# Routed experts: Silu on ScalarE and a product with the routing weight straight from PSUM

### What is the reference?

```python
h = jax.nn.silu((jnp.einsum('td,edh->teh', xf, w1) + b1) * (jnp.einsum('td,edh->teh', xf, w3) + b3))
oe = jnp.einsum('teh,ehd->ted', h, w2) + b2
y = jnp.einsum('te,ted->td', rw, oe)      # rw: softmax scores of the two chosen experts, else 0
z = _expert(xf, sw1, sb1, sw3, sb3, sw2, sb2)   # a shared expert of the same form
return (y + z).reshape(shape)
```

### What was edited?

ScalarE computes Silu of the product in one activation instead of tanh of half of it; the one-hot matrix holds 1.0 instead of 0.5. VectorE's step hi multiplies the silu by the routing weight, which it reads from the PSUM bank of wb; that bank is free again once hi is done. ScalarE's copies wc and GpSimd's products wg are gone, and there are three silu buffers where there were two of tanh. The lists of steps of gpsimd, scalar, tensor and vector are new throughout, in all layers; sync's is not.

```diff
-    FIRSTS, BOTHS, TANHS, COPIES, WEIGHED, HIDDENS = 2, 3, 2, 2, 2, 3
+    FIRSTS, BOTHS, SILUS, HIDDENS = 2, 3, 3, 3
...
-            link(pool.memset(one_hot0, 0.5))
+            link(pool.memset(one_hot0, 1.0))
...
-        if name == "wg":
-
-            at = CHUNKS * g + n
-            rows = slice(0, size[n])
-            pool.wait_ge(both_ready, at + 1)
-            pool.wait_ge(w_copied, at + 1)
-            wait_past(pool, hidden_ready, g, CHUNKS, n + 1 - WEIGHED)
-            pool.tensor_tensor(weighed[rows, at % WEIGHED, :], both[rows, at % BOTHS, :], w_sb[rows, at % COPIES, :],
-                               ALU.mult).then_inc(weighed_ready, 1)
-            pool.wait_ge(weighed_ready, at + 1)
...
         if name == "th":
             act.wait_ge(both_ready, at + 1)
-            wait_past(act, hidden_ready, g, CHUNKS, n + 1 - TANHS)
-            act.activation(tanh[rows, at % TANHS, :], both[rows, at % BOTHS, :], ACT.Tanh, scale=0.5).then_inc(tanh_ready, 1)
-        if name == "wc":
-            act.wait_ge(wb_done, at + 1)
-            wait_past(act, weighed_ready, g, CHUNKS, n + 1 - COPIES)
-            act.copy(w_sb[rows, at % COPIES, :], c.banks.at("m", "wb", n, g)[rows, :]).then_inc(w_copied, 1)
+            wait_past(act, hidden_ready, g, CHUNKS, n + 1 - SILUS)
+            act.activation(silu[rows, at % SILUS, :], both[rows, at % BOTHS, :], ACT.Silu).then_inc(silu_ready, 1)
...
-            ps = c.banks.claim(pe, "m", name, n, g, w_copied, at + 1)
+            ps = c.banks.claim(pe, "m", name, n, g, hidden_ready, at + 1)
...
         if name == "bo":
             dve.wait_ge(up_done[1], at + 1)
             dve.wait_ge(first_ready, at + 1)
-            wait_past(dve, tanh_ready, g, CHUNKS, n + 1 - BOTHS)
-            wait_past(dve, weighed_ready, g, CHUNKS, n + 1 - BOTHS)
+            wait_past(dve, silu_ready, g, CHUNKS, n + 1 - BOTHS)
...
         if name == "hi":
 
-            dve.wait_ge(tanh_ready, at + 1)
-            dve.wait_ge(weighed_ready, at + 1)
+            dve.wait_ge(silu_ready, at + 1)
+            dve.wait_ge(wb_done, at + 1)
             wait_past(dve, down_done, g, CHUNKS, n + 1 - HIDDENS)
-            dve.scalar_tensor_tensor(out=hidden[rows, at % HIDDENS, :], in0=tanh[rows, at % TANHS, :], scalar=1.0,
-                                     in1=weighed[rows, at % WEIGHED, :], op0=ALU.add, op1=ALU.mult)\
-               .then_inc(hidden_ready, 1)
+            dve.tensor_tensor(hidden[rows, at % HIDDENS, :], silu[rows, at % SILUS, :],
+                              c.banks.at("m", "wb", n, g)[rows, :], ALU.mult).then_inc(hidden_ready, 1)
```

Of the orders, two stretches of scalar's list (before, with `le` the router's Exp of group 1) and the same stretches after:

```diff
-        m0.wc3 m0.wc4 m0.wc5 m1.xt m0.th3 m0.th4 m0.th5 m0.wc6 m0.wc7 m0.fi8 m0.th6 m0.fi9 m1.le m0.th7 m0.th8 m0.wc8
-        m0.fi10 m0.wc9 m0.fi11 m0.wc10 m0.th9 m0.th10 m0.wc11 m0.wc12 m0.fi12 m0.th11 m0.th12 m0.y m1.fi0 m1.fi1
...
+        m0.fi1 m0.fi2 m0.fi3 g1.ont g1.y m0.th0 m0.wt m0.fi4 m0.fi5 m0.th1 m0.th2 m0.th3 m0.fi6 m0.fi7 m0.fi8 m0.th4
+        m0.th5 m0.th6 m0.fi9 m1.xt m0.fi10 m0.fi11 m0.th7 m0.th8 m0.th9 m1.le m0.fi12 m0.th10 m0.th11 s0.set m0.th12
```

More of the change, by code:

```diff
@@ L31 @@
     "gpsimd": """
[L32 to L36, removed]
@@ L37 @@
-    "scalar": """
[L38 to L41, removed]
-        m0.wc3 m0.wc4 m0.wc5 m1.xt m0.th3 m0.th4 m0.th5 m0.wc6 m0.wc7 m0.fi8 m0.th6 m0.fi9 m1.le m0.th7 m0.th8 m0.wc8
-        m0.fi10 m0.wc9 m0.fi11 m0.wc10 m0.th9 m0.th10 m0.wc11 m0.wc12 m0.fi12 m0.th11 m0.th12 m0.y m1.fi0 m1.fi1
[L44 to L51, removed]
@@ L52 @@
-    "tensor": """
[L53 to L87, removed]
@@ new lines @@
+        x0.set g0.set g0.ni g0.own0 g1.ni g0.own1 g0.qs g1.qs m0.set g0.to0 g0.to1 g0.no m0.ni g1.to0 g1.to1 g1.no
+        s0.set0 s0.set1 m1.ni s0.set2 s0.set3 s0.set4 s0.set5 s0.set6 m0.no s0.ni s0.kr s0.ks s0.mx0 m1.no s1.ni
+        s0.mx1 s1.kr s1.ks s0.mx2 s0.mx3 s1.mx0 s1.mx1 s1.mx2 s1.mx3 s0.no c0.ni s1.no c1.ni c0.no c1.no""",
+    "scalar": """
+        g0.xt g0.vf0 g0.vf1 g0.q g1.xt g0.ln g0.k g1.q g0.ga g0.G0 g0.G1 g0.kt g1.vf0 g0.D g1.k g1.vf1 g0.st0 g1.ln
+        g0.H g1.ga g0.eL0 g0.eL1 g1.G0 g1.G1 g0.eL2 g0.eL3 g0.pt0 g0.pt1 g0.pt2 g0.st1 g1.kt g1.D g0.pt3 g1.H g0.ont
+        g1.eL0 g1.eL1 g1.st0 g1.st1 g1.eL2 g1.eL3 g0.y g1.pt0 g1.pt1 g1.pt2 g1.pt3 m0.set c0.set m0.xt m0.le m0.fi0
+        m0.fi1 m0.fi2 m0.fi3 g1.ont g1.y m0.th0 m0.wt m0.fi4 m0.fi5 m0.th1 m0.th2 m0.th3 m0.fi6 m0.fi7 m0.fi8 m0.th4
+        m0.th5 m0.th6 m0.fi9 m1.xt m0.fi10 m0.fi11 m0.th7 m0.th8 m0.th9 m1.le m0.fi12 m0.th10 m0.th11 s0.set m0.th12
+        m0.y m1.fi0 m1.wt m1.fi1 m1.fi2 m1.th0 m1.th1 s0.xt s0.k s0.q s0.kp s0.qp m1.fi3 m1.th2 m1.fi4 m1.th3 m1.fi5
+        m1.fi6 m1.fi7 m1.th4 m1.th5 m1.th6 m1.fi8 m1.fi9 m1.fi10 m1.th7 m1.th8 m1.th9 m1.fi11 m1.fi12 m1.th10 m1.th11
+        m1.th12 m1.y s0.b0 s0.b1 s0.b2 s0.b3 s0.b4 s1.xt s1.q s1.k s1.qp s1.kp s0.b5 s0.b6 s0.b7 s0.b8 s0.b9 s0.b10
+        s0.b11 s0.o0 s0.b12 s0.b13 s0.b14 s0.b15 s0.b16 s0.b17 s0.b18 s0.b19 s0.b20 s0.b21 s0.b22 s0.b23 s0.o1 s0.b24
+        s0.b25 s0.b26 s0.b27 s0.b28 s0.o2 s0.b29 s0.b30 s0.b31 s1.b0 s1.b1 s1.b2 s1.b3 s0.o3 s1.b4 s1.b5 s1.b6 s1.b7
+        s1.b8 s1.b9 s1.b10 s1.b11 s1.b12 s0.at s1.b13 s1.o0 s1.b14 s1.b15 s1.b16 s1.b17 s1.b18 s1.b19 s1.b20 s1.b21
+        s1.b22 s1.o1 s1.b23 s1.b24 s1.b25 s1.b26 s1.b27 s1.b28 s1.b29 s1.b30 s1.b31 s1.o2 s1.o3 c0.xt s1.at c0.k c0.sq
+        c0.r c1.xt c1.k c1.sq c1.r""",
```

83 lines of the change are left out of this document (58 added, 25 removed).

### What does the profiler show before the change?

One profiled execution on the slowest core, in us unless ns is written; L12 is line 12 of the kernel. 1 busy time (PEld: TensorE's weight loads), 2 busy tenths in 40 slices (PEclk: granted clock), 3 DMA queues, 4 the chain that ended last, 5 costly groups with the idle time before them and its releaser, 6 DMA issues.

```text
span 340.9 us, 5366 instructions; the slowest of 8 cores (336.7 to 340.9 us)
## 1 busy us (share of the span) xinstructions
PE 292.2 (86%) x1817; PEld 160.1 (47%) x1826; DVE 246.4 (72%) x634; ACT 170.9 (50%) x266; POOL 109.4 (32%) x115
## 2 busy tenths in 40 slices
...
DMA packets 15306, 11.54 MB, mean 34 GB/s; under 512 B 5610, under 2 KB 14653, under 8 KB 14704
## 3 DMA queue, kind: packets, MB, share of 16 engines
...
## 4 chain that ended last, share of the span: by engine, by line
PE 52%; DVE 16%; DMA 10%; issue 7%; POOL 6%; ACT 6%; SPq 2%; DVEq 0%; POOLq 0%; ACTq 0%
PE psum L1054 7%; PE psum L1040 7%; DMA sa_k_rows<-parts_scratch 7%; PE psum L1024 6%; POOL me_weighed L618 3%; DVE sa_maxima L1110 3%; PE psum L1471 3%; PE psum L690 2%; PE psum L1447 2%; DVE me_both L778 2%; PE psum L1481 2%; PE psum L1456 2%; PE psum L1491 2%; PE psum L293 2%; PE psum L710 2%
## 5 line engine op out<-in xcount | busy, mean ns | idle before, releaser
L1110 DVE TENSOR_REDUCE sa_maxima<-psum 128x1 f32<-128x512 f32 x128 | 79.7, 679 | 16.6 <-PE psum L1024 16.4
L984 ACT ACTIVATE sa_probs<-psum 128x1024 f32<-128x1024 f32 x64 | 61.3, 1026 | 32.4 <-PE psum L1040 32.3
L690 PE MATMUL psum<-me_xn_t,weights_up 128*128 128x512 f32 (+1 forms) x104 | 52.0, 615 | 1.6 <-DVE me_both L778 1.6
L1024 PE MATMUL psum<-sa_k_rows,sa_q_rows 125*128 125x512 bf16 x128 | 40.5, 404 | 8.4 <-DMA sa_k_rows<-parts_scratch 8.2
L618 POOL TENSOR_TENSOR me_weighed<-me_both,me_w_sb 128x512 f32<-128x512 f32 (+1 forms) x26 | 35.5, 1364 | 33.9 <-ACT me_w_sb L651 21.3
L1040 PE MATMUL psum<-sa_q_rows,sa_k_rows 128*128 128x512 bf16 x119 | 35.9, 399 | 6.0 <-DMA sa_q_rows<-max_scratch 3.1
L1054 PE MATMUL psum<-sa_probs,sa_v_one 128*32 128x512 f32 x256 | 32.2, 616 | 0.1
L786 DVE SCALAR_TENSOR_TENSOR me_hidden<-me_tanh,me_weighed 128x512 f32<-128x512 f32 (+1 forms) x26 | 21.1, 826 | 14.1 <-issue 7.4
L710 PE MATMUL psum<-weights_down,me_hidden 128*128 128x128 f32 (+1 forms) x208 | 27.3, 280 | 2.1 <-DVE me_hidden L786 2.0
L710 PEld LDWEIGHTS psum<-weights_down,me_hidden 128*128 128x128 f32 (+1 forms) x208 | 25.1, 191 | 7.0 <-DVE me_hidden L786 3.3
L1024 PEld LDWEIGHTS psum<-sa_k_rows,sa_q_rows 125*128 125x128 bf16 x128 | 12.1, 100 | 33.5 <-DMA sa_k_rows<-parts_scratch 8.8
...
## 6 DMA issues: line engine op xcount, KB each, us to landing
...
weights_bias_qk<-in_L_attn_b_qkv SPq DMA_DIRECT2D x16, 0.1 KB, 1.8
```

The costliest lines, as they stand in the source:

```text
L690: pe.matmul(ps[0:size[n], :], up[k][:, n * P:n * P + size[n]], xn_t[:, g % 2, :], start=True, stop=True)\
L984: act.activation(probs[:, unit % UNITS, n % 4, :, :], c.banks.pair_at("s", "b", n, g), ACT.Exp)\
L1024: pe.matmul(claim(), q_rows[half % SLOTS][0:MAX_ROW, h % HALF, j * P:(j + 1) * P], k_rows[half % SLOTS][0:MAX_ROW, h % HALF, :], start=Tru ...
L1110: dve.tensor_reduce(maxima[:, g % 2, n:n + 1], c.banks.at("s", "a", n, g), AX.X, ALU.max)\
```

### What were the times without the change?

| | |
|---|---|
| time, median of 2 runs | 344.99 us (343.93 to 346.06) |
| the profiled execution's own time | 342.73 us |
| its span, slowest core (6) | 340.9 us (all cores 336.7 to 340.9) |
| mean granted TensorE clock by core | 0.935 to 0.953 |
| PE busy (matmul) | 292.2 us, 86% |
| DVE busy (VectorE) | 246.4 us, 72% |
| ACT busy (ScalarE) | 170.9 us, 50% |
| POOL busy (GpSimd) | 109.4 us, 32% |
| chain that ended last | PE 52%, DVE 16%, DMA 10%, issue 7%, POOL 6%, ACT 6% |

### What did the forecast say?

The prediction took nearly full TensorE as the bound, with 9.2 us idle from 100 to 200 us; half of that, 4.6 us, off 345.0 us, and zero for new orders elsewhere, gave 340.4 us, range 333 to 348.

### What happened to the run time?

The kernel now needs 3.9% more time.

| kernel | time, us (median, lowest to highest, runs) | profiled execution: time, span, us | mean granted clock, by core |
|---|---|---|---|
| before, run beside it | 346.82 (341.86 to 352.03, 10) | 340.9 (the span shown ahead) | 0.935 to 0.953 |
| after | 362.14 (357.2 to 365.58, 11) | 360.12, 358.4 | 0.859 to 0.882 |

The kernel after takes 1.0392 times the time of the kernel before (95% interval 1.0284 to 1.0501): it is slower. In some executions of both kernels part of the cores show a lower granted clock and the time is longer; ratios given with an interval leave the slow executions out, so that 1.0392 is not 362.14 / 346.82.

A forecast was written before the change was run, and what follows sets the result against it.

The forecast's parts named there:

- the idle time from which it was worked out: TensorE's idle time from 100 to 200 us, 9.2 us, taken as all this stage can give; half was counted.
- the new orders elsewhere I count as zero: Changed step orders outside the 100 to 200 us stage: claimed to add zero to the time.
- The gain at the experts: From 100 to 200 us: half of TensorE's 9.2 us idle time is regained, 4.6 us.
- The wait for the rows of the attention's keys: 3.9 us of TensorE's idle time, 160 to 180 us: earlier loads of the attention's rows should recover part.
- VectorE's hidden step: In the experts, the product from PSUM takes 744 ns instead of 826, saving 2.1 us of VectorE over 26 steps.
- The attention, where the prediction kept the earlier start but did not multiply it: Behind the experts' stage, TensorE (87.86 of 100 us) and VectorE (82.19) are full enough that an earlier start is only kept.
- The rival, table loads and banks held too long: Experts: ScalarE table reloads around the router's Exp and held weight banks stall TensorE, 5.4 us, 350.4 us; slower by over 2%: 0.13.

### Why was the prediction wrong?

The forecast was 340.4 us with a range of 333 to 348, and 362.14 us was measured. The kernel became slower through a part of the diff that the sum had set to zero. At the experts the gain came in nearly the forecast size, but for the most part not out of the idle time from which it was worked out. With the clock back the span is 9.0 us shorter than before, not 4.6, as the attention gains too.

**The main cause.** In the profiled execution of the kernel after the granted TensorE clock is 0.81 on all eight cores from about 17.3 to about 176 us, with stretches at 0.50 (of the two levels, 1.2 and 2.4 GHz, 0.81 is neither: 0.81 x 2.4 = 1.95 GHz). On the slowest core that makes 0.73 in the mean from 20 to 100 us, where the kernel before has 0.96. It comes from the new orders in the first layer. With only the first layer's steps put in the new order and the experts left as they were, the kernel before took 366.84 us instead of 347.21, at clocks of 0.76 and 0.82 from 20 to 100 and 100 to 200 us. With two GpSimd steps exchanged in the kernel after, and nothing else, it took 333.0 us where the kernel before took 344.45 beside it, ratio 0.9739 (0.97 to 0.9779). The difference of the two kernels, in three pieces of their slowest cores' spans (us):

| stretch | before | after | after, two GpSimd steps exchanged |
|---|---|---|---|
| start to the first `weights_up` product | 91.3 | 109.2 | 92.5 |
| from there to the last `weights_down` product | 107.3 | 112.4 | 103.1 |
| from there to the end | 142.3 | 136.8 | 136.3 |
| span | 340.9 | 358.4 | 331.9 |

Between the last two columns, 16.7 us are lost in the first layer, 9.3 in the experts and 0.5 behind them. The low clock ends at about 176 us, within the experts' piece: there it is 0.78 in the mean from 109.2 to 176.4 us and 1.00 from there to 221.6. The Trainium skill, page "TensorE: Matmul & The Clock Gate", section "Seeing it yourself", tells of a peak-current limiter that takes TensorE to 13/16 of its clock, 1.95 GHz. The rows agree in the level, 0.81.

**The step that failed** is "the new orders elsewhere I count as zero". Behind it stood another that was not said: that the clock of before, 0.98 in 100 to 200 us, would be that of after. The sum worked on idle time of TensorE alone, 9.2 us, and the loss came in the length of its products. One `weights_up` product went from 614 to 689 ns, while the engine's idle time from 100 to 200 us shrank from 9.2 to 3.0 us. A range of 333 to 348 had no room for a clock that changes for 160 us.

How the early order acts on the clock is open. In the kernel after, GpSimd clears two scratch tiles from 6.97 us on, before the second group's reciprocal deviation, and VectorE's four steps on the first group, beside them, are slow. GpSimd's and VectorE's first instructions there, from the timeline of core 4 (start, us):

```profile
6.97 1.81 POOL L1232 MEMSET gs_q_own<- 128x2048 f32 x1
8.71 1.81 POOL L1234 MEMSET gs_p_own<- 128x2048 f32 x1
12.71 1.01 POOL L230 TENSOR_TENSOR gs_pre_rstd<-gs_pre_vareps,neg_half 128x4 f32<-128x4 f32 x1 [2.20 <-DVE gs_pre_vareps L216]
```

```profile
6.95 4.22 DVE L222 TENSOR_SCALAR gs_xn<-x_res,gs_pre_meanvar,gs_pre_rstd 128x128 f32<-128x128 f32 x4 [1.21 <-POOL gs_pre_rstd L230]
```

and with the two steps exchanged, core 6:

```profile
9.60 1.01 POOL L230 TENSOR_TENSOR gs_pre_rstd<-gs_pre_vareps,neg_half 128x4 f32<-128x4 f32 x1 [2.70 <-DVE gs_pre_vareps L216]
10.67 1.80 POOL L1232 MEMSET gs_q_own<- 128x2048 f32 x1
```

```profile
6.94 1.11 DVE L222 TENSOR_SCALAR gs_xn<-x_res,gs_pre_meanvar,gs_pre_rstd 128x128 f32<-128x128 f32 x4 [1.21 <-POOL gs_pre_rstd L230]
...
11.11 5.14 DVE L222 TENSOR_SCALAR gs_xn<-x_res,gs_pre_meanvar,gs_pre_rstd 128x128 f32<-128x128 f32 x4 [1.65 <-PE psum L1342]
```

The second group's reciprocal deviation comes 12.71 - 9.60 = 3.11 us earlier. VectorE is not spared by the exchange: the clearings then stand beside its four steps on the second group, which take 5.14 us. What the runs rule out: the expert arithmetic; the exchange by itself (in the kernel before, the opposite exchange took 1.0139 times its time, with no core at 0.81); the cores' common start (24 warm-up products in place of 16 spread it over 1.42 us and the time was still 362.71 us); and what TensorE does up to 17 us by itself (with 24 warm-ups and the exchange the kernel took 334.71 us, though one of its cores begins each TensorE step from 11 to 17 us within 0.03 us of a core that falls to 0.81 without the exchange). Eight warm-up products in the kernel after, with GpSimd's new order kept, gave 335.28 us. So TensorE's part counts as well, be it the missing eight products or the slower ones behind the pause that they leave.

**The gain at the experts, forecast at 4.6 us,** was near in size, and that was in part luck. With the clock back, the expert stage is 107.3 - 103.1 = 4.2 us shorter. The stage on the slowest core, before and with the two steps exchanged (us; busy time and instructions of PE, PEld, DVE, ACT and POOL; granted clock, DMA share, GB/s):

```profile
91.30:198.60 107.30, 98.30 (x434) 53.72 (x432) 78.65 (x184) 54.09 (x99) 56.40 (x44) 0.98 0.10 29
```

```profile
92.50:195.60 103.10, 95.43 (x426) 53.26 (x424) 74.65 (x187) 44.32 (x73) 22.80 (x19) 0.97 0.11 32
```

TensorE's idle time fell only from 9.0 to 7.7 us, by 1.3 of the 4.2; the other 2.9 us are busy time, with 8 TensorE instructions fewer in the stage, and no run separates what they are. The wait for the rows of the attention's keys, which earlier loads were to shorten, stayed: 3.4 us before, 3.5 us after the exchange. VectorE's hidden step was sized at 744 ns and took 680, so that it gives 26 x 0.146 = 3.8 us and not 2.1.

**The attention, where the prediction kept the earlier start but did not multiply it,** was mis-sized. With the two steps exchanged, the first exponential of the attention starts 4.65 us earlier than before and the end comes 9.0 us earlier; the other 4.35 us are gained behind it. From the timelines of ScalarE, the first exponential, before:

```profile
203.38 1.02 ACT L984 ACTIVATE sa_probs<-psum 128x1024 f32<-128x1024 f32 x1 [3.90 <-PE psum L1040]
```

and with the two steps exchanged:

```profile
196.50 1.28 ACT L961 ACT_TABLE_LOAD   x1
198.73 1.94 ACT L961 ACTIVATE sa_probs<-psum 128x1024 f32<-128x1024 f32 x2 [0.95 <-PE psum L1017]
```

VectorE's waits for TensorE at the attention's maxima (us, times, longest), first before (200 to 310 us), then exchanged (198 to 302 us):

```profile
DVE sa_maxima L1110 <- PE psum L1024: 13.3, 10, 4.7
```

```profile
DVE sa_maxima L1087 <- PE psum L1001: 4.6, 7, 2.5
```

VectorE waited 8.7 us less, and TensorE was busy for 92.81 of the 100 us from 200 on, not 87.86, at a clock of 0.98, not 0.93. The longest of these waits, 4.7 us, goes back to one place. Before, TensorE waits there for the second sequence's key rows and works at the lower level of its clock behind the wait (its timeline; then the stretch behind the wait, columns as above):

```profile
240.24 2.31 PE L1024 MATMUL psum<-sa_k_rows,sa_q_rows 125*128 125x512 bf16 x5 [4.77 <-DMA sa_k_rows<-parts_scratch]
```

```profile
240.00:245.00 5.00, 4.76 (x21) 1.32 (x22) 3.27 (x6) 0.00 (x0) 1.16 (x3) 0.53 0.01 2
```

With the two steps exchanged there is no such wait on this core (1.6 us at most on the others, where the kernel before has 1.9 to 4.3), and the clock stays at 1.00:

```profile
240.00:245.00 5.00, 4.88 (x30) 1.47 (x28) 4.93 (x9) 3.33 (x4) 0.00 (x0) 1.00 0.44 123
```

That the attention's own new order did this, and not its earlier data, was not run apart.

**The rival, table loads and banks held too long, at 350.4 us,** gave the right side for a reason that does not hold. The loads are there, four of 1283 ns in the experts and at the attention's start, one of them ahead of the attention's first exponential, as the row at 196.50 us shows. The Trainium skill, page "ScalarE activation tables: per-element evaluation and per-set limits", section "What a function is on this engine", puts two sets this far apart; the trace agrees to the nanosecond. But they stand on ScalarE, busy for 44.41 of 100 us in that stage. With the clock back TensorE waited for the hidden step for only 1.4 us ahead of its `weights_up` products in the whole expert stage, and the kernel with all four loads is the faster one.
